# A mixture-of-experts kernel: four accumulators for the second expert stage, and its weight loads in six parts

## The diff under test

In the second expert stage the scatters go round four accumulators, so a scatter waits for the one four tiles earlier. Accumulators 2 and 3 are zeroed before the stage. From the last but one group of four tiles on, scatters use accumulators 0 and 1 alone; accumulators 2 and 3 are then loaded (16 loads of 256 KB), and VectorE adds them to each other behind its last tile (`add_early`). In the summing up VectorE makes two additions for each of the eight row tiles (`add_rest_early`, `add_first`) where it made one (`add_rest`). From the fifth expert on, an expert's weights come in six parts (four of 192 KB, then 256 KB, then two of 128 KB counted as one part), at most two parts under way; an expert's loads begin when the one before has landed. The first expert stage keeps its two accumulators and whole loads.

```diff
-        acc_d = [nc.dram_tensor(f"x_rows_{i}", [(NT + 1) * P, D], F32).ap() for i in range(2)]
+        acc_d = [nc.dram_tensor(f"x_rows_{i}", [(NT + 1) * P, D], F32).ap() for i in range(4)]
...
+                for q in range(2, self.A):
+                    for j in range(NT):
+                        sp.dma_start(acc[q][j * P:(j + 1) * P, :], zero).then_inc(self.acc_in, 16)
...
+            def load_in_parts(self, sp, e, s):
+
+                a, b, rest = self.w_in[0], self.w_in[1], self.I - P
+                even, odd = 48 * e - 64, 64 * e - 128
+
+                def rows(c):
+                    sp.dma_start(self.gur[:, s, c, :], self.wgu[e, c * P:(c + 1) * P, :]).then_inc(self.w_in[c % 2], 16)
+
+                def after(there, n):
+                    sp.wait_ge(there, n)
+                    sp.sem_inc(go_sp, 1)
+                rows(0)
+                rows(1)
+                after(a, even + 16)
+                rows(2)
+                after(b, odd + 16)
+                rows(3)
+                after(a, even + 32)
+                sp.dma_start(self.dr[:, s, 0, :], self.wd[e, 0:P, :]).then_inc(a, 16)
+                after(b, odd + 32)
+                sp.dma_start(self.dr[0:rest, s, 1, :], self.wd[e, P:self.I, :]).then_inc(b, 16)
+                sp.dma_start(self.dr[P - rest:P, s, 1, :], self.wd[e, P:self.I, :]).then_inc(b, 16)
+                after(a, even + 48)
+                sp.wait_ge(b, odd + 64)
+                sp.sem_inc(self.w_there, 1)
...
-                        self.load(sp, e, s)
-                        if R == 4:
-                            self.landed(sp, s + 1, 2 * it + (s + 1) // 2)
-                if R == 4:
-                    self.landed(sp, 1, self.E // 2)
+                        if R == 2:
+                            self.load(sp, e, s)
+                        else:
+                            self.load_in_parts(sp, e, s)
...
                 n = 4 * nq + 4
+                if self.A == 4:
+                    add_early(dve)
                 self.last_low(dve, n - 3, 0)
...
-            def scatter(self, pool, j, t, g):
-                p = g % 2
+            def scatter(self, pool, landed, t, g, two=None):
 
                 pool.wait_ge(self.si_s, t + 1 + self.CR)
                 pool.wait_ge(self.y_s, t + 1 + self.CR)
-                pool.wait_ge(self.scat[p], 16 * (j + 2))
+                pool.wait_ge(self.scat[g % self.A], 16 * landed)
+                if two is not None:
+                    pool.wait_ge(self.scat[(g + 2) % 4], 16 * two)
...
+                        if two and not last and q == 1:
+                            pool.sem_inc(done_s, 1)
...
+            if stage:
+                sp.wait_ge(done_s, 3)
+                for h in range(2):
+                    for i in range(NT):
+                        sp.dma_start(early[h][:, i, :], acc_d[2 + h][i * P:(i + 1) * P, :]).then_inc(exp1.acc_in, 16)
...
+        def add_early(dve):
+            dve.wait_ge(exp1.acc_in, 16 * 6 * NT)
+            for i in range(NT):
+                last = nc.vector.tensor_tensor(early[0][:, i, :], early[0][:, i, :], early[1][:, i, :], ALU.add)
+            link(dve, last)
+
+        def add_rest_early(dve, i):
+            dve.wait_ge(rest_full, NT + i + 1)
+            nc.vector.tensor_tensor(early[0][:, i, :], early[0][:, i, :], bank(REST_BANK[i]), ALU.add).then_inc(rest_s, 1)
+
+        def add_first(dve, i):
+            dve.wait_ge(first_in, 16 * NT * 2)
+            dve.wait_ge(rest_s, NT + i + 1)
+            nc.vector.tensor_tensor(x_sb[:, i, :], x_sb[:, i, :], early[0][:, i, :], ALU.add).then_inc(rest_s, 1)
...
-                add_rest(dve, i, 1)
+                add_rest_early(dve, i)
+            for i in range(NT):
+                add_first(dve, i)
```

More of the change, by code:

```diff
@@ L112, in program @@
         part = carve(big, 20480, NT * D, F32, "p (t d) -> p t d", t=NT)
+        early = [ctxN[:, h, :, :].rearrange("p k d -> p (k d)").bitcast(F32).rearrange("p (t d) -> p t d", t=NT)
+                 for h in range(2)]
         def bank(b, n=1):
@@ L897, in program @@
         blank_s = sem("blank_table_ready")
-        pads_in = sem("spare_rows_stored")
         tab_in = sem("table_blanked_or_loaded")
@@ L1028, in __init__ @@
                 self.rows_in = sem(f"{name}_rows_stored")
-                self.pads_in = pads_in
                 self.meta_s = sem(f"{name}_rows_to_gather")
@@ L1044, in __init__ @@
                 self.y_s = sem(f"{name}_result_weighted")
-                self.scat = [sem(f"{name}_scatter_done_{i}") for i in range(2)]
+                self.A = 4 if self.paired else 2
+                self.scat = [sem(f"{name}_scatter_done_{i}") for i in range(self.A)]
                 self.NLD = 4 if self.paired else 2
@@ L1062, in norm_high @@
                     act.wait_ge(self.nt_full, self.b + j)
-                    act.wait_ge(self.rows_in, 16 * j)
-                if j == 1:
-                    act.wait_ge(self.pads_in, 16 * (self.stage + 1))
+                    act.wait_ge(self.rows_in, 16 * (j + 1))
                 nc.scalar.activation(row16[:, 0, :], row32, ACT.Copy).then_inc(self.xhi_s, 1)
@@ L1093, in norm_sp @@
                     if j >= 1:
-                        sp.wait_ge(self.rows_in, 16 * j)
+                        sp.wait_ge(self.rows_in, 16 * (j + 1))
                     row = xn[:, 1, :].bitcast(U32)
@@ L1097, in norm_sp @@
                     if j == 0:
-                        sp.dma_start(self.rows_d[NT * P:, 0:D], row).then_inc(self.pads_in, 16)
+                        sp.dma_start(self.rows_d[NT * P:, 0:D], row).then_inc(self.rows_in, 16)
             def blank_sp(self, sp):
@@ L1274, in sp @@
                     self.landed(sp, R - 2, R // 2)
+                    self.landed(sp, R - 1, R // 2)
                     sp.wait_ge(self.x_full, 3 + self.CR)
@@ L1493, in to_tokens, with added @@
                 return last
+            def added(self, it, q):
+                return 2 * it + q // 2 if self.A == 2 else it + 1 + q // 2
             def move_rows(self, act, t, p):
@@ L1517, in weigh @@
                 if landed is not None:
-                    act.wait_ge(self.scat[g % 2], 16 * landed)
+                    act.wait_ge(self.scat[g % self.A], 16 * landed)
                 nc.scalar.activation(self.y[g], bank(6 + g % 2), ACT.Copy).then_inc(self.y_s, 1)
@@ L1531, in act_quad @@
                     if last and q == 3:
-                        self.last_high(act, 2 * it + 1, t - 2, 0)
+                        self.last_high(act, self.added(it, q), t - 2, 0)
                     elif not (first and q < 2):
-                        self.weigh(act, None if first else 2 * it + q // 2, t - 2, (q + 2) % 4)
+                        self.weigh(act, None if first else self.added(it, q), t - 2, (q + 2) % 4)
                     if not last or q == 0:
@@ L1542, in act @@
                 nq = self.quads(act)
-                act.wait_ge(self.acc_in, 16 * 2 * NT)
+                act.wait_ge(self.acc_in, 16 * self.A * NT)
                 _, e1, e2 = self.experts(act, 0, 0, 3)
@@ L1555, in act @@
                 n = 4 * nq + 4
-                self.last_high(act, 2 * nq + 2, n - 2, 1)
+                self.last_high(act, self.added(nq, 2) + (self.A == 2), n - 2, 1)
                 self.move_h(act, n - 1, 1)
-                self.last_high(act, 2 * nq + 2, n - 1, 2)
+                self.last_high(act, self.added(nq, 2) + (self.A == 2), n - 1, 2)
             def last_high(self, act, landed, t, k):
                 act.wait_ge(self.d_full, t + 1 + self.CR)
-                act.wait_ge(self.scat[(k + 1) % 2], 16 * landed)
+                act.wait_ge(self.scat[(k + 1) % self.A], 16 * landed)
                 nc.scalar.activation(self.last_y[k][:, 0, :], bank(6 + (k + 1) % 2), ACT.Copy).then_inc(self.y_s, 1)
@@ L1581, in rows_out @@
                 if landed is not None:
-                    dve.wait_ge(self.scat[g % 2], 16 * landed)
+                    dve.wait_ge(self.scat[g % self.A], 16 * landed)
                 nc.vector.tensor_copy(self.si[g], self.row_numbers(t)).then_inc(self.si_s, 1)
@@ L1622, in dve_quad @@
                     elif not (first and q < 2):
-                        self.rows_out(dve, None if first else 2 * it + q // 2, t - 2, (q + 2) % 4)
+                        self.rows_out(dve, None if first else self.added(it, q), t - 2, (q + 2) % 4)
                     self.make_h(dve, t, p)
@@ L1681, in gather, with pool_quad @@
                                              in_offset=bass.IndirectOffsetOnAxis(ap=self.gi[g], axis=0)).then_inc(self.xg_in[g], 16)
-            def scatter(self, pool, j, t, g):
-                p = g % 2
+            def scatter(self, pool, landed, t, g, two=None):
                 pool.wait_ge(self.si_s, t + 1 + self.CR)
                 pool.wait_ge(self.y_s, t + 1 + self.CR)
-                pool.wait_ge(self.scat[p], 16 * (j + 2))
+                pool.wait_ge(self.scat[g % self.A], 16 * landed)
```

(61 more changed lines are left out.)

## The computation

```python
x = x + _L0_xattn_ref(_layernorm(x), mask, ctx, ctx, wq, wk, wv, wo)
x = x + _L0_ffn_ref(_layernorm(x), w_gate, wi_0, wi_1, wo)           # 8 experts, 2 for a token
x = x + _L1_xattn_ref(_layernorm(x), ctx, mask)
x = x + _L1_ffn_ref(_layernorm(x), gate_w, w_gate, w_up, w_down)

def _L1_ffn_ref(x, gate_w, w_gate, w_up, w_down):    # E=32 experts, H=512, I=192
    routing_weights = softmax(xt @ gate_w.T)
    top_w, top_idx = top_k(routing_weights, 8)       # full_w: these 8, scaled to sum 1
    g = silu(einsum('th,ehi->eti', xt, w_gate))
    u = einsum('th,ehi->eti', xt, w_up)
    y = einsum('eti,eih->eth', g * u, w_down)
    return einsum('eth,te->th', y, full_w)
```

## Baseline

| what | value |
|---|---|
| time before, median of 3 runs | 908.06 us (907.57 to 909.14) |
| profiled execution, its own time | 915.26 us |
| profiled execution, span | 913.5 us |
| mean granted TensorE clock of that execution | 0.954 |
| busy share of the span: PE, DVE, ACT, POOL | 87%, 61%, 56%, 47% |
| q1 (plain loads and stores), share of 16 DMA engines | 31.1% |
| q0 (GpSimd's indirect DMAs), share of 16 DMA engines | 24.8% |

### One profiled run, no edit

One profiled execution on the slowest core, in us unless ns is written; L12 is line 12 of the kernel. 1 busy time (PEld: TensorE's weight loads), 2 busy tenths in 40 slices (PEclk: granted clock), 3 DMA queues, 4 the chain that ended last, 5 costly groups with the idle time before them and its releaser, 6 DMA issues.

```text
span 913.5 us, 19482 instructions
## 1 busy us (share of the span) xinstructions
PE 793.0 (87%) x5266; PEld 435.9 (48%) x5267; DVE 561.5 (61%) x1598; ACT 514.0 (56%) x778; POOL 428.3 (47%) x355
## 2 busy tenths in 40 slices
PE   6899999999946998988899548998888898999895
PEld 3344445555424554444455235555545455555552
DVE  6643445555555475577888654665566665657575
ACT  6542234444544776423555426777677776677760
POOL 4692000210013676330176753666656576667762
PEclk9999999999967999998999759999999999999998
DMA  9651200200114787693121127997798898988767
GB/s 326 243 161 70 81 35 24 47 24 25 44 29 141 225 236 178 131 337 117 46 72 49 38 65 213 260 243 217 188 255 226 252 251 207 257 222 242 143 92 278
DMA packets 85842, 143.74 MB, mean 157 GB/s; under 512 B 19461, under 2 KB 36101, under 8 KB 85792
## 3 DMA queue, kind: packets, MB, share of 16 engines
q1 hardware_dynamic: 58880, 93.49, 31.1%
q0 software_dynamic: 24320, 49.45, 24.8%
q10 hardware_dynamic: 2592, 0.19, 0.2%
HBM read 106.25 MB, written 41.28 MB: 161 GB/s over the span
## 4 chain that ended last, share of the span: by engine, by line
PE 53%; DMA 14%; DVE 13%; issue 10%; ACT 5%; DVEq 2%; ACTq 2%; POOL 1%; POOLq 0%; SPq 0%
PE pst L199 38%; PE pst L1436 5%; DMA x_rows<-xT,row_no 5%; DMA x_rows<-mid,row_no 4%; DMA mid<-moe_normalised_rows,row_no 3%; PE pst L1491 2%; PE pst L553 2%; PE pst L1409 2%; ACT big L1304 2%; DMA big<-in_L_ffn_wo_dram 1%; DVE big L1311 1%; PE pst L1424 1%; ACT mid L1499 1%; DVE mid L1588 1%; PE pst L1079 1%
## 5 line engine op out<-in xcount | busy, mean ns | idle before, releaser
L199 PE MATMUL pst<-big,mid 128*128 (+1 forms) x1392 | 275.7, 349 | 17.9 <-ACT mid L1499 14.1
L199 PEld LDWEIGHTS pst<-big,mid 128*128 128x128 f16 x1392 | 133.8, 99 | 125.4 <-issue 31.4
L1120 POOL DMA_INDIRECT moe_tokens_of_experts<-token_no,small x70 | 71.9, 1027 | 247.3 <-DVE small L1205 229.1
L1436 PE MATMUL pst<-big,mid 128*128 x520 | 128.4, 379 | 0.1
L1499 ACT ACTIVATE mid<-pst 128x1024 f16<-128x1024 f16 x100 | 102.4, 1024 | 25.7 <-PE pst L1409 23.3
L1690 POOL DMA_INDIRECT x_rows<-mid,row_no x48 | 90.0, 1875 | 56.3 <-DMA x_rows<-xT,row_no 26.7
L1690 POOL DMA_INDIRECT x_rows<-xT,row_no x46 | 82.0, 1783 | 57.3 <-DMA x_rows<-mid,row_no 18.0
L1588 DVE SCALAR_TENSOR_TENSOR mid<-pst,small,mid 128x192 f32<-128x192 f32 (+1 forms) x100 | 42.7, 427 | 104.0 <-ACT mid L1505 103.4
L199 PE MATMUL pst<-ctxN,mid 128*128 128x512 f16 x384 | 88.2, 386 | 0.0
L1309 DVE TENSOR_TENSOR big<-big (+2 forms) x40 | 74.6, 1865 | 9.2 <-issue 9.2
L1680 POOL DMA_INDIRECT mid<-moe_normalised_rows,row_no x52 | 56.5, 1087 | 41.2 <-DVE row_no L1571 17.1
(11 more groups left out here) (243 smaller groups left out, 1270.4 us busy)
## 6 DMA issues: line engine op xcount, KB each, us to landing
big<-in_L_ffn_w_gate_dram SPq DMA_DIRECT2D x32, 768.0 KB
big<-in_L_ffn_wi_dram SPq DMA_DIRECT2D x8, 1024.0 KB, 6.4
big<-in_L_ffn_w_down_dram SPq DMA_DIRECT2D x32, 256.0 KB
big<-in_L_ffn_w_down_dram SPq DMA_DIRECT2D x64, 128.0 KB
moe_normalised_rows<-xn SPq DMA_DIRECT2D x18, 256.0 KB, 2.0
mid<-in_ctx_dram SPq DMA_DIRECT2D x16, 256.0 KB, 5.1
big<-in_ctx_turned_dram SPq DMA_DIRECT2D x16, 256.0 KB, 6.4
x_rows<-big SPq DMA_DIRECT2D x16, 256.0 KB, 3.0
```

What stands on the lines that cost most here:

```text
L199: last = nc.tensor.matmul(dst, stationary(a, c), moving(b, c), start=(k == 0), stop=(k == 3 * len(parts) - 1))
L1120: nc.gpsimd.indirect_dma_start(out=self.tab_d[:, :], out_offset=bass.IndirectOffsetOnAxis(ap=self.addr[j % 2][:, k:k + 1], axis=0), in_=to ...
L1436: last = nc.tensor.matmul(bank(6 + p), hT[:, k, :], self.d[:, s, h, c, :], start=(q == 0), stop=(q == len(seq) - 1))
```

## Timing with the edit

Slower: a run takes 9.4% more time than it did.

The changed kernel took 993.50 us (median of 4 runs, 989.79 to 995.82) against 907.82 us before (905.43 to 909.14). The ratio is 1.094, with a 95% interval from 1.090 to 1.098: 9.4% slower. The profiled execution of the changed kernel took 991.76 us, with a span of 990.0 us.

The account below looks back on a forecast made before the run. The prediction took TensorE to set the pace where the change acts, held up by gathers. It summed 16 us saved in the tiles and 10 us paid at the end to about 6 us net, 902 us, range 886 to 918.

Parts of the forecast that it names:

- TensorE is held up by late gathers: Second expert stage's tiles: TensorE idles 23.7 us ahead of transposes, mostly for gathers; two thirds, 16 us, taken as saved.
- The end gets 10 us longer: Kernel's end: eight early VectorE additions ahead of the one-hot products, 5 us; eight before the last sums, 5 or 10.
- Saved 16, paid 10, so 6 us faster: Whole kernel: 16 us saved in the tiles less 10 us paid at the end, about 6 us net, 902 us.
- the other side: Weight loads: three rounds, 12 to 15 us per expert against about 11; end near 930 us; chance of slower 0.33.
- Parts relieve the DMA engines: Second expert stage: gathers share DMA engines, 82 to 86% busy, with whole experts' loads; loads in parts act on that.

## Looking back

### Why the prediction was wrong

The main cause is the limit of two weight parts under way. It made the weight loads the pace of the second expert stage: 13.8 us for each of 28 experts, in the place of about 10.8 us that an expert's tiles took (345 us for 32 experts). The parts alone, on the kernel before, took 984.55 us (+8.6%); the same parts without waits between them took 913.16 us in the otherwise unchanged new kernel, against 993.50 us with them. While an expert's parts were on their way, ScalarE waited at the split of its weights (71.4 us in 18 waits), with the next tile's rows behind it, and TensorE idled 75.5 us ahead of its gate and up products where it had idled 11.9 us.

- *TensorE is held up by late gathers, 23.7 us, and the change takes two thirds of that, 16 us, away.* The wait was read rightly, and four accumulators with whole loads did shorten it from 23.7 to 8.2 us (the idle time ahead of the gate and up products rose from 11.9 to 15.1 us). Loads in parts weren't needed for that. But by the medians the four accumulators, with the new end taken out, saved 4.9 us, so the term was mis-sized threefold. The likely reason is that the rows came from an execution of before whose tiles ran long. From the first gate and up product of the stage to VectorE's last operation ahead of the one-hot products it took 343.2 us (546.86 to 890.07), against 328.5 us (549.23 to 877.77) with four accumulators and the old end: 14.7 us less, near the forecast. That execution of before was 915.26 us long, 8.6 us above the median of 906.68 us beside those runs, while the other lay at its median. Its tiles began no later and its end took the same 23.4 us, so the excess seems to lie in the tiles, and an estimated 6 us of the 14.7 us are left. There is no second profile of before to confirm it.
- *The end gets 10 us longer, by twice eight additions on VectorE.* The direction and the places were right, the size was about 13.4 us. With four accumulators, whole loads and the new end (914.86 us), in the chain of waits (start us, us, what), the eight early additions stand where the prediction put them:

```profile
877.51 4.83 DVE ctxN L1817 x8
882.34 0.02 issue
882.37 0.70 DVE mid L1705
883.07 0.05 issue
883.11 1.89 PE pst L1519 x4
885.00 2.13 PE pst L1464 x5
887.13 10.47 PE pst L1519 x44
```

The same place with four accumulators and whole loads, but the old end:

```profile
877.77 0.61 DVE mid L1703
...
878.43 1.04 PE pst L1519 x4
879.46 1.08 PE pst L1464 x5
880.54 9.51 PE pst L1519 x44
```

The early additions took 4.83 us, as estimated (5 us). After the products came the second set of eight additions, 7.0 us from 898.3 us on, where 5 or 10 us were forecast. The last sums began at 905.26 us, 7.7 us behind the end of the products (897.60), where they had begun 0.7 us behind it before. For a third part the prediction had no term: the pause of 5.2 us left TensorE at a lower clock, and the three groups of products took 14.5 us in the place of 11.6 us, about 3 us more.
- *Saved 16, paid 10, so 6 us faster.* The step that failed is that this sum had no term for the weight loads at all. The prediction treated the parts as a relief for the gathers and put their price into the other side, at 33%. The rows to decide that were in the trace of the kernel before: SyncE waited 190.2 us for free buffers and 13.8 us for landings, so whole loads had slack. The limit took more than that slack: SyncE then waited 247.4 us for landings, no longer for a buffer, and the kernel took 993.50 us.
- *On the other side, a round of two parts takes 4 to 5 us, an expert's load takes 12 to 15 us and the kernel ends near 930 us.* The mechanism was the one that came true, and 13.8 us lies in that range. The end drawn from it was wrong: 28 loads at 13.8 us from 549 us on last until 936 us, and the last tiles, the loads of accumulators 2 and 3, the sums and the store came after it, 54 us more: 990 us. Estimated that way, 12 to 15 us each would have given 549 + 28 x 12 + 54 = 939 to 549 + 28 x 15 + 54 = 1,023 us; 930 us was below the low end of its own premise.
- *Parts relieve the DMA engines.* They did, and that was no gain: their share fell to 72 to 79% in the middle of the tiles because too little was asked of them (with whole loads and four accumulators it was 90%, and the kernel took 914.86 us). An expert is 1.25 MB (768 + 256 + 2 x 128 KB); at 13.8 us this is 95 GB/s.

With two parts under way an expert's six parts land in three rounds of two, and why a round takes so long is seen in the landings. Of the 56 landings of 192 KB in the chain of waits of the changed kernel, 14 took 2.27 to 2.5 us and 27 took 4 to 6 us. The Trainium skill, page "DMA: Bandwidth & Descriptors", section "Anatomy of one DMA — SWDGE (gpsimd) path", gives a fit of about 2.0 us plus the bytes at 436 GB/s for one DMA on the GpSimd path, so an estimated 2.45 us for 192 KB. The short landings agree with it, though these loads come from SyncE; the long ones took about twice that. By the Trainium skill's fit three rounds would be an estimated 7 to 8 us, where the trace shows 13.8 us. Scatters, gathers and a second part were under way on the same engines; that they make the difference between 2.4 and 6 us was not tried by itself.

The clock isn't the cause in the tiles. It was granted at 0.83 of full speed from 660 to 760 us, but there TensorE was busy only 64.87 of 100 us; it waited for weights. The clock fell after such waits: after the 5.51 us of idle time that ended at 666.95 us it was 0.54 in the next 3.85 us. TensorE's gate, up and down products took 20.7 us more in the tiles than before (187.3 + 104.3 against 172.8 + 98.1 us), and its idle time ahead of transposes and gate and up products grew by 44.6 us (80.2 against 35.6 us). But in the chain of waits from 549 to 936 us landings of weights are 85%, and nearly all of the rest is SyncE's own issuing and gaps.

### What to carry to other kernels

Before a limit is put on loads under way, compare two times: that of a round among the other traffic, times the rounds of a unit, and that in which the unit is used up. Here 13.8 us for an expert's weights stood against 10.8 us for its tiles, and with a whole expert's parts under way at once the load took 10.9 us, just enough (915.99 us). Where the issuing queue mostly waits for free buffers, the loads have slack, and its size is what such a limit may add before it costs time; and a pace that a slower load would set is to be multiplied out to its end, not guessed. Where an engine works in order, data that it waits for also holds back what stands behind it: here a product that didn't need the late weights idled TensorE 5.51 us. More accumulators have to be summed: 4.9 us saved in the tiles didn't pay for about 13.4 us at the end.

### What the runs showed of the hardware

Cutting an expert's 1.25 MB into seven DMAs in the place of four made no measurable difference as long as they were issued together (913.16 against 914.86 us). With at most two of them under way the kernel took 993.50 us. Whether the bytes under way or the number of waits in a row makes that difference was not separated.

With four accumulators, whole loads and the new end, TensorE idled 5.2 us ahead of the one-hot products and its clock fell from full speed to half. Stretches of that run: us, busy time of PE, PEld, DVE, ACT and POOL, granted clock, DMA share, GB/s.

```profile
545.00:877.50 332.50, 307.37 (x2232) 182.67 (x2232) 211.15 (x717) 248.38 (x381) 234.23 (x156) 0.99 0.90 239
877.50:882.40 4.90, 0.34 (x3) 0.17 (x3) 4.87 (x10) 0.49 (x1) 0.51 (x1) 0.97 0.84 196
882.40:887.20 4.80, 4.09 (x10) 1.49 (x11) 2.94 (x12) 0.03 (x1) 0.00 (x0) 0.50 1.03 389
887.20:897.70 10.50, 10.38 (x44) 4.33 (x42) 5.32 (x9) 0.57 (x1) 0.00 (x0) 0.92 0.42 157
```

So the pause cost more than its own length: after VectorE's 4.83 us of additions the products ran at 0.50 of 2.4 GHz, that is 1.2 GHz, in the next 4.8 us, and took about 3 us more than with the old end, which has no such pause.
